# Causal mask of a maximum pass: added by VectorE in the instruction that takes the maximum

## What was changed

TensorE no longer writes a mask into the bank before the scores; each score product opens its own region. VectorE reads the scores of one head and the last columns of a wide mask table of 128 x 512 (zeros, with the triangle of -3e38 in its last 128 columns), adds them, multiplies by -1 and keeps the minimum, in one instruction for each head, which also writes all the sums to a bf16 tile. The bf16 copies of mask and identity, made once at the start, go.

```diff
-        ident_sb = sb("ident_sb", [P, P]); mask_f = sb("mask_f", [P, P])
-        ident_bf = sb("ident_bf", [P, P], BF16); mask_bf = sb("mask_bf", [P, P], BF16)
+        ident_sb = sb("ident_sb", [P, P]); mask_sb = sb("mask_sb", [P, S])
+        sums = sb("sums", [P, 2, S], BF16)
...
                 unit = ps[:, M + use % 2, :]
                 w = (i + 1) * P
-                diagonal = unit.rearrange("p (h s) -> p h s", s=stride)[:, :, w - P:w]
-                pe.matmul(diagonal, ident_bf[:, :], mask_bf[:, :].rearrange("p (o s) -> p o s", o=1).broadcast_to([P, n, P]),
-                          start=True, stop=False, skip_group_check=True)
                 for k in range(n):
                     at = k * stride
                     last = pe.matmul(unit[:, at:at + w], stack[0:KZ, n_half % PLACES, 0, h0 + k - HH * (u // NAH), i * P:(i + 1) * P],
-                                     stack[0:KZ, n_half % PLACES, 1, h0 + k - HH * (u // NAH), 0:w], start=False, stop=(k == n - 1), skip_group_check=True)
+                                     stack[0:KZ, n_half % PLACES, 1, h0 + k - HH * (u // NAH), 0:w], start=True, stop=True)
                 last.then_inc(m_full, 1)
...
                 dve.wait_ge(m_full, use + 1)
+                if use >= 2:
+                    dve.wait_ge(m_free, use - 1)
                 unit = ps[:, M + use % 2, :].rearrange("p (h s) -> p h s", s=stride)
-                dve.tensor_reduce(negmax[:, h0:h0 + n, i], unit[:, :, 0:(i + 1) * P], AX_X, ALU.max,
-                                  negate=True).then_inc(m_free, 1)
+                w = (i + 1) * P
+                for k in range(n):
+                    ins = dve.tensor_tensor_reduce(sums[:, use % 2, k * stride:k * stride + w], unit[:, k, 0:w],
+                                                   mask_sb[:, S - w:S], -1.0, 3.0e38, ALU.add, ALU.min,
+                                                   negmax[:, h0 + k:h0 + k + 1, i])
+                ins.then_inc(m_free, 1)
```

More of the change, by code:

```diff
@@ L404, in _ @@
                 sp.dma_start(dst[:, :], src).then_inc(qk_in, 16)
-            for dst, src in ((cos_sb, cos), (sin_sb, sin), (mask_f, mask),
+            for dst, src in ((cos_sb, cos), (sin_sb, sin), (mask_sb, mask),
                              (wv_sb, wv), (wo_sb, wo), (router_sb, router)):
@@ L837, in _ @@
                     if key == (0, 1):
-                        pe.wait_ge(setup_v, 6)
                         pe.wait_ge(setup_p, 3)
@@ L1052, in _ @@
                     rope_products(*key)
[L1053 to L1056, removed]
                 elif kind == "rope" and key[0] == 0:
@@ L1119 @@
         "cos": table(np.cos), "sin": table(np.sin), "ident": np.eye(P, dtype=np.float32),
-        "mask": np.triu(np.full((P, P), NEG, np.float32), 1),
+        "mask": np.pad(np.triu(np.full((P, P), NEG, np.float32), 1), ((0, 0), (S - P, 0))),
         "router": np.asarray(L0_ffn_router_w).T, "bias": L0_ffn_experts_bias,
```

## The program it belongs to

```python
scores = jnp.einsum('bhqd,bhkd->bhqk', q, k) / dk ** 0.5
causal = jnp.tril(jnp.ones((S, S), dtype=bool))
scores = jnp.where(causal, scores, -jnp.inf)
attn = jax.nn.softmax(scores, axis=-1)
out = jnp.einsum('bhqk,bhkd->bhqd', attn, v)
```

## Where the time went without the edit

| | |
|---|---|
| time, median of three runs | 770.35 us |
| time of the profiled execution | 766.37 us |
| its span | 764.5 us |
| TensorE products, busy | 609.9 us (80%) |
| VectorE, busy | 481.5 us (63%) |
| ScalarE, busy | 329.6 us (43%) |
| GpSimd, busy | 333.0 us (44%) |
| chain that ended last: TensorE, GpSimd, VectorE | 37%, 17%, 16% |
| reductions of the maximum pass (line 883), 352 | 214.4 us busy |
| mask products (line 673), 352 | 92.3 us busy |
| score products of the maximum pass (line 677), 512 | 137.7 us busy |

### Profiler output for the unedited kernel

How to read it: one execution, slowest core, us unless ns; L and a number is a source line. 1 busy time by engine, 2 the same in 40 slices (tenths; PEclk the granted TensorE clock), 3 DMA queues, 4 the chain that set the end, 5 groups by cost and what they waited for, 6 DMA issues and landing times.

```text
span 764.5 us, 14443 instructions
## 1 busy us (share of the span) xinstructions
PE 609.9 (80%) x4715; PEld 423.3 (55%) x4715; DVE 481.5 (63%) x1294; ACT 329.6 (43%) x770; POOL 333.0 (44%) x531
## 2 busy tenths in 40 slices
PE   3098887998869989999797889999798896776740
PEld 1032434653645668668555666678577775576640
DVE  6478575776555667867466787786477641573352
ACT  0101555456234636564355445655454465322320
POOL 9003335245176412432866623426565363644313
PEclk9656799999899999999899999999899999989985
DMA  2371112012033543353446525532565457545741
GB/s 62 97 232 45 56 57 86 15 56 77 25 121 114 157 126 100 103 180 92 135 121 180 157 62 160 142 111 66 186 185 153 111 160 208 139 135 160 230 124 55
DMA packets 76968, 91.36 MB, mean 120 GB/s; under 512 B 9696, under 2 KB 60256, under 8 KB 75360
## 3 DMA queue, kind: packets, MB, share of 16 engines
q1 hardware_dynamic: 72800, 82.06, 36.3%
q0 software_dynamic: 4096, 8.40, 3.8%
HBM read 67.95 MB, written 22.09 MB: 118 GB/s over the span
## 4 chain that ended last, share of the span: by engine, by line
PE 37%; POOL 17%; DVE 16%; issue 12%; DMA 10%; SPq 4%; ACT 3%; POOLq 0%; DVEq 0%; ACTq 0%
PE ps L804 7%; PE ps L710 6%; POOL rows_in L476 6%; POOL yg L486 5%; PE ps L677 4%; PE ps L816 4%; DMA stack<-parts_scratch 4%; PE ps L696 3%; DMA parts_scratch<-parts 3%; PE ps L650 3%; SPq L356 3%; PE ps L673 3%; DVE negmax L883 3%; POOL probs L464 2%; POOL parts L323 2%
## 5 line engine op out<-in xcount | busy, mean ns | idle before, releaser
L883 DVE TENSOR_REDUCE negmax<-ps 128x1 f32<-128x384 f32 (+3 forms) x352 | 214.4, 638 | 99.7 <-PE ps L677 96.8
L464 POOL TENSOR_SCALAR_AFFINE_SELECT probs<-probs 128x256 f32<-128x256 f32 (+1 forms) x320 | 115.1, 366 | 259.6 <-ACT probs L528 257.3
L528 ACT ACTIVATE probs<-ps 128x512 f32<-128x512 f32 x320 | 186.6, 597 | 77.3 <-PE ps L696 75.3
L677 PE MATMUL ps<-stack 96*128 96x512 bf16 (+3 forms) x512 | 137.7, 325 | 0.0
L696 PE MATMUL ps<-stack 99*128 99x384 bf16 (+3 forms) x512 | 125.1, 309 | 4.5 <-ACT probs L528 4.4
L673 PE MATMUL ps<-mask_bf,ident_bf 128*128 128x128 bf16 (+2 forms) x352 | 92.3, 262 | 42.0 <-issue 19.1
L804 PE MATMUL ps<-xgT,w_tile 128*128 128x128 f32 x792 | 109.6, 282 | 12.0 <-ACT xgT L579 6.5
L804 PEld LDWEIGHTS ps<-xgT,w_tile 128*128 128x128 f32 x792 | 101.5, 196 | 17.9 <-ACT xgT L579 8.3
L1007 DVE SCALAR_TENSOR_TENSOR gate<-th,ps 128x256 f32<-128x256 f32 x131 | 54.5, 416 | 80.5 <-ACT th L585 80.4
L673 PEld LDWEIGHTS ps<-mask_bf,ident_bf 128*128 128x128 bf16 x352 | 35.4, 101 | 95.2 <-DVE negmax L883 40.6
L710 PE MATMUL ps<-probs,va 128*32 128x512 f32 (+3 forms) x1024 | 81.1, 460 | 8.6 <-POOL probs L464 8.6
(11 more groups left out here) (114 smaller groups left out, 725.9 us busy)
## 6 DMA issues: line engine op xcount, KB each, us to landing
w_tile<-in_experts SPq DMA_DIRECT2D x99, 384.0 KB, 3.6
stack<-parts_scratch SPq DMA_DIRECT2D x96, 128.0 KB
rows_out<-y_routed SPq DMA_DIRECT2D x99, 64.0 KB, 3.4
parts_scratch<-parts SPq DMA_DIRECT2D x8, 768.0 KB, 4.3
xg<-rows_in SPq DMA_DIRECT2D x21, 256.0 KB, 4.0
rows_in<-zeros SPq DMA_DIRECT2D x2, 1472.0 KB, 11.1
x_t<-in_x SPq DMA_DIRECT2D x8, 256.0 KB, 3.2
x_r<-in_x SPq DMA_DIRECT2D x8, 256.0 KB, 4.7
```

The costliest lines, as they stand in the source:

```text
L464: pool.affine_select(out=area, in_=area, compare_op=ALU.is_ge, fill=0.0, base=0, pattern=pattern, channel_multiplier=-1).then_inc(masked, 1)
L528: act.activation(probs[:, (s * NB + v) % PRING, :], ps[:, SC + v % 2, :], ACT.Exp, scale=SCALE).then_inc(exp_done, 1)
L677: last = pe.matmul(unit[:, at:at + w], stack[0:KZ, n_half % PLACES, 0, h0 + k - HH * (u // NAH), i * P:(i + 1) * P], stack[0:KZ, n_half % ...
L883: dve.tensor_reduce(negmax[:, h0:h0 + n, i], unit[:, :, 0:(i + 1) * P], AX_X, ALU.max, negate=True).then_inc(m_free, 1)
```

## Timing with the edit

The kernel now needs 1.1% more time.

The changed kernel takes 776.75 us (median, 770.72 to 781.83) where the kernel before, run beside it, takes 768.33 us (763.73 to 771.51). The ratio is 1.011, with a 95% interval of 1.0078 to 1.0143: slower by some 8.4 us. The profiled execution of the changed kernel took 783.72 us, above the slowest of these (781.83), so the whole of a difference between its trace and another is not to be read as the change.

The account below looks back on a forecast made before the run. TensorE and VectorE were both taken as nearly full, in fixed order: VectorE's some 77 us more gives back TensorE's 36 us gain and adds about 5 us early, 15 us more in all, so 785 us, between 748 and 822.

Parts of the forecast that it names:

- the 15 that were named: Whole kernel: the change was expected to add 15 us in all; slower by over 1% had 0.52.
- VectorE's 77 us more: VectorE's maximum-pass reductions: 512 instructions instead of 352 add 36 us, writing out their values 41 us, some 77 us.
- an engine with 62 of 66 us taken: Busy 70 us stretch: VectorE, about 9 us fuller, holds up gates and hidden products and gives TensorE's gain back.
- The strongest way to the other side: Value writing costs nothing visible, VectorE under 60 of 70 us, two thirds of 36 us gained: 748 us; faster 0.27.
- TensorE's 36 us: Maximum passes: removing 352 mask products, 512 x 128 columns at about 0.07 us, gives TensorE back about 36 us.
- the 92 us of the page: Profile page's figure for the mask products on TensorE, which the prediction rejected for about 36 us.
- Five us in the first maximum passes: First maximum passes, before the experts' work fills TensorE: VectorE's added work lengthens the path directly by about 5 us.

## Review

### Why the prediction was right on the direction and wrong on the mechanism

**The outcome.** It was 785 us between 748 and 822, slower with 0.52; 776.75 us came out, 8.4 us slower instead of the 15 that were named. The direction and the range held. The reasons mostly did not: it gave VectorE 77 us more, of which 13.3 came, and TensorE 36 us less, of which 5 to 10 showed in the time. Both terms were far too large and their errors went opposite ways, so that the direction came out right is in good part luck. What held is that VectorE's half of the change outweighs TensorE's.

**The main cause.** Before, a unit of four heads, or of two, was one reduction over 512 columns. The change makes it four instructions, or two. With these 96 of 352 units reduced by one instruction again, and the new instruction kept on the others, the kernel took 762.02 us, 0.9896 of the kernel before (0.9864 to 0.9929); the changed kernel stood at 1.011 (1.0078 to 1.0143). The splitting is worth 2.1%, some 16 us, and outweighs the gain of the rest. The traces place it: the last reduction of the maximum passes starts at 579.92 us with these units reduced at once and at 597.50 us in the changed kernel without the second wait that the change puts before each unit (779.28 us, against 762.02 on the same chip). So 17.6 of the 19.2 us between these two traces arise within the passes. The run with the units reduced at once also took the mask and the read-outs out of them; the old reduction, split in four and two, was not run. VectorE's timeline of the changed kernel, one unit of four heads (start us, duration us, engine, line):

```profile
140.39 0.29 DVE L883 CUSTOM_DVE_ANT_0 sums<-ps,mask_sb 128x128 bf16<-128x128 f32 x1 [5.57 <-PE ps L674]
140.61 0.08 DVE L883 DVE_READ_ACCUMULATOR2_ANT negmax<- 128x1 f32 x1
140.61 0.28 DVE L883 CUSTOM_DVE_ANT_0 sums<-ps,mask_sb 128x128 bf16<-128x128 f32 x1
140.82 0.08 DVE L883 DVE_READ_ACCUMULATOR2_ANT negmax<- 128x1 f32 x1
140.82 0.28 DVE L883 CUSTOM_DVE_ANT_0 sums<-ps,mask_sb 128x128 bf16<-128x128 f32 x1
141.03 0.08 DVE L883 DVE_READ_ACCUMULATOR2_ANT negmax<- 128x1 f32 x1
141.03 0.29 DVE L883 CUSTOM_DVE_ANT_0 sums<-ps,mask_sb 128x128 bf16<-128x128 f32 x1
141.24 0.08 DVE L883 DVE_READ_ACCUMULATOR2_ANT negmax<- 128x1 f32 x1
```

And of the kernel before, a single reduction of a unit of four heads, and two that stand end to end:

```profile
133.58 0.69 DVE L883 TENSOR_REDUCE negmax<-ps 128x4 f32<-128x512 f32 x1 [3.03 <-PE ps L677]
...
137.83 1.28 DVE L883 TENSOR_REDUCE negmax<-ps 128x4 f32<-128x512 f32 x2
```

An instruction of 128 columns starts 0.21 us behind the one before it, so four take some 0.85 us. A reduction of 512 columns has a record of 0.69 us, but two end to end take 1.28 us, so the second starts 1.28 - 0.69 = 0.59 us behind the first; most other pairs lie at 0.60 to 0.63. With 0.61 us, a unit of four heads costs about 0.24 us more. Instructions of 256 columns start 0.35 us apart (145.53 and 145.88 us in the changed kernel's timeline), so a unit of two heads costs about 0.09 us more: 32 x 0.24 + 64 x 0.09 = 13.4 us, and VectorE's busy time rose by 13.3 us.

**Why 13 us of an engine that is 63% busy come out as 16 us.** These units come first in each half of a maximum pass. Two stretches that begin shortly before the first of them hold much the same work in both traces. With the units of several heads reduced at once (length, busy us and counts of TensorE, its weight loads, VectorE, ScalarE and GpSimd, then clock, DMA share, GB/s):

```profile
134.00:150.00 16.00, 12.58 (x100) 9.24 (x101) 10.17 (x43) 5.15 (x11) 3.00 (x6) 0.89 0.11 32
...
430.00:470.00 40.00, 35.11 (x272) 27.16 (x272) 31.74 (x118) 18.78 (x47) 13.73 (x27) 0.91 0.40 112
```

The changed kernel:

```profile
137.00:157.00 20.00, 16.55 (x97) 11.56 (x98) 11.11 (x68) 4.85 (x9) 2.83 (x6) 0.66 0.08 27
...
439.00:485.00 46.00, 40.35 (x275) 29.96 (x276) 33.55 (x146) 19.43 (x48) 14.12 (x28) 0.81 0.37 100
```

TensorE's 100 and 272 products take 16 and 40 us there, 97 and 275 take 20 and 46 us here. VectorE's own work grew by 0.9 and 1.8 us in them, while the granted clock fell from 0.89 to 0.66 and from 0.91 to 0.81. The same stretches of the changed kernel without the second wait:

```profile
137.00:157.00 20.00, 16.05 (x100) 11.72 (x101) 11.19 (x68) 5.29 (x11) 2.84 (x6) 0.66 0.06 18
440.50:483.50 43.00, 36.22 (x276) 27.07 (x277) 33.33 (x146) 19.56 (x48) 14.08 (x28) 0.92 0.39 106
```

The first stretch is the same there. The second takes 43 us at 0.92, so that 3 of its 6 us more come without a lower mean clock; the other 3, and the fall to 0.81, only the changed kernel's own trace shows. TensorE's timeline in the second stretch, with the units reduced at once:

```profile
435.19 0.63 PE L674 MATMUL ps<-stack 96*128 96x128 bf16 x4
...
440.18 0.49 PE L741 MATMUL ps<-ident_sb,x 128*128 128x128 f32 x2 [0.38 <-DVE x L929]
440.84 0.44 PE L741 MATMUL ps<-ident_sb,x 128*128 128x128 f32 x2 [0.17 <-DVE x L929]
...
442.94 1.14 PE L801 MATMUL ps<-x1T,w_shared 128*128 128x128 f32 x8
...
444.39 2.36 PE L707 MATMUL ps<-probs,va 128*32 128x512 f32 x32
```

and in the changed kernel:

```profile
444.56 0.64 PE L674 MATMUL ps<-stack 96*128 96x128 bf16 x4
...
450.20 1.00 PE L741 MATMUL ps<-ident_sb,x 128*128 128x128 f32 x4 [0.75 <-DVE x L925]
...
453.19 2.05 PE L801 MATMUL ps<-x1T,w_shared 128*128 128x128 f32 x8
...
455.92 4.03 PE L707 MATMUL ps<-probs,va 128*32 128x512 f32 x32
```

From a unit of four heads to the transposes that wait for the layer norm, whose last step stands in VectorE's queue among these units, it is 4.99 us there (435.19 to 440.18) and 5.64 us here (444.56 to 450.20; 5.26 us without the second wait). Soon after, the same eight products take 2.05 us instead of 1.14, and the same 32 take 4.03 us instead of 2.36: 1.2 GHz instead of 2.4 (2.05 and 2.97 us without the second wait, where the clock rises again among the 32).

That the split units cost the 16 us is shown by the run that took the splitting back; that the longer waits brought the clock down is what the two traces suggest, and no run isolated it. By the mean clocks of the runs, 0.895 and 0.906, the changed kernel spends 2 x (1 - 0.895) x 777 = 163 us at 1.2 GHz against 2 x (1 - 0.906) x 762 = 143 us; 20 us more at half rate cost 10 us at most, an estimate, and the rest would be plain delay. That delay costs without a lower clock is seen where the mask products were put back into the changed kernel as dead work, their result overwritten by the scores: that trace has about 135 us at 1.2 GHz against 136 before, and its last reduction still starts 7.4 us later (585.06 against 577.65 us). Over the runs, at a clock of 0.907 against 0.912, VectorE's half of the change made the kernel 1.27% slower (0.57 to 1.97%). The Trainium skill, in "TensorE: Matmul & The Clock Gate", Part 1, says that the default state is throttled and that activity releases the throttle; the clocks of 0.905, 0.912 and 0.928 with none, one and two mask products agree.

**The step that failed: VectorE's 77 us more.** The prediction added records, 250 us for 512 instructions against 214 us, and 41 us of read-outs, as if they stood end to end. The records were priced right, and the read-out's 0.08 us was guessed right at 82 ns. But an instruction starts before the record of the one in front has ended, and the read-out runs in just that overlap: in the timeline above the next instruction starts at 140.61 together with it. VectorE rose by 13.3 us. The Trainium skill, in "VectorE: DVE Perf Modes", section on two Vector instructions with no wait between them, has it that an operation with an accumulator output is two instructions; the trace agrees, and shows that the second one is all but free here.

**The step that hung on it: an engine with 62 of 66 us taken.** VectorE went from 52.8 to 54.5 us in that busy stretch of 70. The strongest way to the other side had just that condition, a read-out that costs nothing visible and VectorE under 60 of 70 us, and 748 us as its price. The condition came true and the time did not: a share of busy time over 70 us does not tell which instruction TensorE is waiting for.

**TensorE's 36 us.** The prediction was right not to take the 92 us of the page. Even 36 us was far above what they are worth on the path: with the mask left out and the old reduction kept, the kernel gained 0.62% (761.31 us), and with the mask products doubled it lost 1.35% (775.57 us). So they are worth 5 to 10 us. The traces part the two: with the products doubled the last reduction of the passes starts at 587.84 us instead of 577.65, but with the mask left out it starts no earlier (577.97 us), and the 6 us by which that trace is shorter lie behind it, where no mask product stands. The prediction named no cause for that beside VectorE; the clock, which was higher the more of these products there were, may be one.

**Five us in the first maximum passes.** The prediction had them lengthen the path by 5 us. VectorE was busy there for as long as before (36.59 and 36.58 of 50 us), but did less in that time: the first reduction of the second sequence starts at 85.29 us instead of 83.45, so 1.8 us.

### What to carry to other kernels

Count an operation's price by start to start in a run of its own kind, not by its record: short records overlap, and splitting one instruction of 512 columns into four of 128 costs about 0.24 us though no record looks dear. Where a new instruction can do only one row of a batch at a time, keep the old one for the batches: so kept, and with the maximum unmasked there, this change was 1.0% faster instead of 1.1% slower. Where TensorE is the fullest engine, look up the granted clock in each stretch before and after: with less work on it here, more of the time was at 1.2 GHz. And ask a trace where the time was gained: here some of it lay in a stretch that the change does not touch.

### What the runs showed of the hardware that was not expected

The read-out of an accumulator takes 82 ns and sits almost wholly inside the end of the record before it (140.61 to 140.69, where that record ends at 140.68), so 512 of them added next to nothing to VectorE's busy time.

TensorE's granted clock moved with the number of small products it was given, 0.905, 0.912 and 0.928 with none, one and two for each unit, and 352 more of them, about 36 us at 0.07 us for 128 columns, cost 10 us. The number of products is not all that moves it: with none of them, and a second wait on VectorE's own count before each old reduction, it was 0.894.

The stretch behind the last maximum reduction holds nothing that any of these kernels changes. With the mask left out, before, with the mask left out and the second wait put in, and with two mask products for each unit it took:

```profile
577.97:758.50 180.53, 120.84 (x984) 102.43 (x982) 88.03 (x338) 66.25 (x196) 80.19 (x112) 0.92 0.51 152
577.65:764.50 186.85, 125.33 (x985) 106.90 (x983) 88.47 (x338) 66.28 (x196) 80.17 (x112) 0.89 0.52 146
582.88:771.10 188.22, 128.86 (x984) 109.34 (x982) 88.19 (x338) 66.63 (x196) 80.12 (x112) 0.87 0.50 145
587.84:776.90 189.06, 128.02 (x985) 108.28 (x983) 88.56 (x338) 66.75 (x196) 80.07 (x112) 0.87 0.50 144
```

The same work took 180.5 to 189.1 us, longer at the lower granted clock. These are one trace of each kernel. So differences of several us between these kernels need not arise where they differ. Of the 12.6 us by which the trace with the second wait alone is longer, 7.7 lie here; why the clock was lower there is not explained.
